# Four-sample embedding tiles, later word gathers, weight rounding moved to the experts, and no two-constant operations on GpSimd in the last network

**Profile.** The page is one execution under the profiler, slowest core; times in us unless marked ns, Lnnn a source line. Parts: engine busy times, 40 slices in busy tenths (PEclk is TensorE's granted clock), DMA queues, the critical chain, the costliest instruction groups (busy, mean ns, idle before and its releaser), DMA issues. The chain is left out here.

```text
span 1557.1 us, 40752 instructions
## 1 busy us (share of the span) xinstructions
PE 1388.8 (89%) x14512; PEld 1185.3 (76%) x14512; DVE 1057.3 (68%) x2399; ACT 964.9 (62%) x3423; POOL 512.8 (33%) x550
## 2 busy tenths in 40 slices
PE   3518999999959999999998999999999999956678
PEld 2417888888749999999997788888888888845545
DVE  5307888888647787777875566667766667645676
ACT  1107999999824454444544677777767777745554
POOL 8303444444422112122120222222222223129945
PEclk9759999999969999999999999999999999988875
DMA  7210000000000000000000000000000000000002
GB/s 231 80 43 27 30 27 27 27 27 27 1 14 15 8 13 13 7 13 7 13 7 1 2 2 1 0 0 0 0 0 0 0 0 0 0 1 0 0 24 72
DMA packets 17380, 29.69 MB, mean 19 GB/s; under 512 B 2737, under 2 KB 7919, under 8 KB 17330
## 3 DMA queue, kind: packets, MB, share of 16 engines
q1 hardware_dynamic: 15794, 26.50, 5.4%
q0 software_dynamic: 1536, 2.53, 0.6%
HBM read 24.07 MB, written 3.74 MB: 18 GB/s over the span
## 5 line engine op out<-in xcount | busy, mean ns | idle before, releaser
L1148 ACT ACTIVATE f_silu<-f_psD 128x228 f32<-128x228 f32 x256 | 92.2, 360 | 192.9 <-PE f_psD L275 191.5
L790 POOL TENSOR_TENSOR a_E<-a_E,a_rinv 114x912 f32<-114x912 f32 x64 | 109.3, 1709 | 283.9 <-DVE a_rinv L830 283.9
L816 DVE TENSOR_REDUCE a_rmax<-a_psS 114x8 f32<-114x912 f32 x128 | 141.7, 1107 | 78.6 <-PE a_psS L522 76.0
L717 ACT ACTIVATE a_E<-a_E,a_exp_scale 114x114 f32<-114x114 f32 x512 | 191.5, 382 | 0.5 <-DVE a_E L822 0.5
L850 DVE TENSOR_TENSOR a_qkT_low<-a_psM,a_qkT_high 128x456 f16<-128x456 f32 (+1 forms) x192 | 118.6, 625 | 62.8 <-ACT a_qkT_high L683 53.0
L1266 DVE TENSOR_TENSOR f_hid<-f_silu,f_psW 128x228 f32<-128x228 f32 x256 | 99.8, 390 | 82.9 <-ACT f_silu L1148 65.9
L790 POOL TENSOR_TENSOR f_x<-f_x,a_rinv 114x912 f32<-114x912 f32 x64 | 108.8, 1709 | 119.5 <-DVE a_rinv L830 119.5
L717 ACT ACTIVATE f_x<-f_x 114x114 f32<-114x114 f32 x512 | 144.0, 288 | 0.0
L273 PE MATMUL f_psU<-f_late_high,f_hid_high 128*114 128x256 bf16 x512 | 141.7, 277 | 1.1 <-DVE H L1286 0.8
L273 PE MATMUL a_psM<-a_xT_high,a_late_high 128*128 128x228 f16 x512 | 136.6, 267 | 3.7 <-DVE a_xT_low L850 3.7
L275 PE MATMUL f_psU<-f_late_high,f_hid_low 128*114 128x256 bf16 x512 | 139.6, 273 | 0.0
(11 more groups left out here) (261 smaller groups left out, 4307.5 us busy)
## 6 DMA issues: line engine op xcount, KB each, us to landing
a_next_piece<-f_late_dram SPq DMA_DIRECT2D x16, 256.0 KB, 2.6
a_after_piece<-a_late_dram SPq DMA_DIRECT2D x16, 256.0 KB, 2.8
f_next_piece<-a_late_dram SPq DMA_DIRECT2D x16, 256.0 KB, 2.6
f_x<-patches_dram SPq DMA_DIRECT2D x11, 333.0 KB, 6.1
out_dram<-H SPq DMA_DIRECT2D x32, 114.0 KB
H<-tok_rows SPq DMA_DIRECT2D x32, 37.0 KB
raw_f_gate<-f_gate_dram SPq DMA_DIRECT2D x1, 768.0 KB, 4.2
raw_f_up<-f_up_dram SPq DMA_DIRECT2D x1, 768.0 KB, 5.7
```

The costliest lines, as they stand in the source:

```text
L717: m = act.activation(E[d][0:S, n, :], E[d][0:S, n, :], ACT.Exp, scale=scale, accum_out=rsum[d][0:S, n:n + 1])
L790: pool.tensor_tensor(E[d][0:S], E[d][0:S], rinv[d][0:S, :].unsqueeze(2).to_broadcast([S, 8, S]), ALU.mult).then_inc(scaled, 1)
L816: dve.tensor_reduce(rmax[d % 2][0:S, :], psS[0:S, :, 0:S], AX.X, ALU.max).then_inc(max_done, 1)
L1148: act.activation(act_s[j % 2][:].rearrange("p s k -> p (s k)"), psD[j % 2][:, 0:PAIR], ACT.Silu).then_inc(silu_done, 1)
```

**Starting point.**

| | before |
|---|---|
| median of three runs | 1557.43 us |
| profiled execution, its own time | 1559.22 us |
| span of its profile | 1557.1 us |
| TensorE busy | 1388.8 us (89%) |
| VectorE busy | 1057.3 us (68%) |
| ScalarE busy | 964.9 us (62%) |
| GpSimd busy | 512.8 us (33%) |
| mean granted TensorE clock | 0.936 |

**Reference program.**

```python
h = concat([cls_token, patches(x) @ W.T + b], axis=1) + pos_embedding      # 32 samples, 1 + 36 rows of 256
h = concat([h, embeddings[x_txt]], axis=1)                                # and 77 words: 114 rows
h = h + attention0(layernorm(h))                                          # 16 heads of 16
h = h + top4_of_64_experts(layernorm(h))                                  # width 32 each, silu
h = h + attention1(layernorm(h))                                          # 16 heads of 64
h = h + quant_ffn(layernorm(h))

def _act_fake_quant(x, clip):    scale = sigmoid(clip) * max(abs(x)) / 127
                                 return clip(round(x / scale), -128, 127) * scale
def _weight_fake_quant(w):       scale = max(abs(w), axis=1) / 127
                                 return clip(round(w / scale), -128, 127) * scale
def quant_ffn(x):                                                         # 256 -> 704 -> 256
    xq = _act_fake_quant(x, clip_x)
    gate, up = xq @ _weight_fake_quant(w_gate).T, xq @ _weight_fake_quant(w_up).T
    return _act_fake_quant(silu(gate) * up, clip_down) @ _weight_fake_quant(w_down).T
```

**Patch.** The embedding works on nine tiles of 128 rows: the first holds patches 32 to 35 (counted from 0) of all samples, each other one 32 patches of four samples. The class rows are made once and stored by themselves. The results go to H in 36 stores of 32 rows, four per tile, and one for the class rows. Only the words of 12 samples are gathered there; those of the other 20 are gathered by GpSimd in the slots of the first attention, two samples a slot. The weights of the quantised network are loaded, measured (VectorE), rounded (ScalarE) and turned (TensorE, in the last slot) in the experts stage. The rows of a normalisation are formed with an operation that takes two tensors and one column. In the first pass of the last network GpSimd only divides, adds the rounding constant and forms two products of six; VectorE clips the turned rows from PSUM, and ScalarE takes the constant off. The biases are laid out on 128 partitions before they are split, the `sel` and `iota` constants are built on ScalarE and TensorE, and each split weight is loaded in one DMA.

```diff
-MADE = 16
+MADE = 14
 DUOS = 4
 BIASES = 2 * D + 1024
 MASKED = -3.0e38
 EPS = 1.0e-5
 TOK_K = 768 // P
-TOK_G = 3
+EARLY = 12
+CHUNK = 768
...
-def run_slots(eng, slot, tail=1):
-    slot(Pair(0))
-    with eng.Fori(0, (NPAIR - 1 - tail) // 2) as i:
-        slot(Pair(1, i))
-        slot(Pair(2, i))
+def run_slots(eng, slot, tail=1, head=1):
+    for n in range(head):
+        slot(Pair(n))
+    with eng.Fori(0, (NPAIR - head - tail) // 2) as i:
+        slot(Pair(head, i))
+        slot(Pair(head + 1, i))
...
+def gather_words(pool, t, H, idx, b):
+    return pool.indirect_dma_start(H[NIMG:S, b, :], None, t["emb"],
+                                   bass.IndirectOffsetOnAxis(ap=idx[:, b:b + 1].bitcast(U32), axis=0))
...
-            dve.tensor_scalar(dst(s), rows_of(self.H, q, s), self.mv[0:S, s, 0:1], self.rstd[0:S, s:s + 1],
-                              ALU.subtract, ALU.mult).then_inc(ready, 1)
-def attention(nc, name, H, c, w, HD, sb, psum, sem, final=None, late=None, room=None):
+            dve.scalar_tensor_tensor(dst(s), rows_of(self.H, q, s), self.mv[0:S, s, 0:1],
+                                     self.rstd[0:S, s:s + 1].to_broadcast([S, D]), ALU.subtract, ALU.mult).then_inc(ready, 1)
...
+            def gather(p, n):
+                b = EARLY + 2 * p.p0 + n
+                if words and p.i is None and b < B:
+                    words[1](pool, b).then_inc(words[0][p.p0 % 2], 16)
+            def gathered(p):
+                if words and p.i is None and 2 <= p.p0 < (B - EARLY) // 2 + 2:
+                    pool.wait_ge(words[0][p.p0 % 2], 32 * (p.p0 // 2))
             norm.root(pool, Pair(0))
             def slot(p):
@@ -797,14 +804,17 @@
                     norm.root(pool, p.shift(1))
                 scale_rows(p, 3, back=True)
                 scale_rows(p, 0)
+                gathered(p)
+                gather(p, 0)
                 if late and not ended(p):
                     split.low(pool, p, late["split"])
                 scale_rows(p, 1)
                 if final and not p.first:
                     final["norm"].root(pool, p.shift(-1))
                 scale_rows(p, 2)
-            run_slots(pool, slot)
+                gather(p, 1)
+            run_slots(pool, slot, head=13 if words else 1)
...
+    banks = Banks(front, front, front, [(k, ("quant", k)) for k in range(2 * ITILES + KC)])
...
+            for dst, src in ((gate_up[:, 0:ITILES], t["f1_gate"]), (gate_up[:, ITILES:2 * ITILES], t["f1_up"]),
+                             (down_rows, t["f1_down"])):
+                sp.dma_start(dst, src).then_inc(f1_in, 16)
...
+                elif use[0] == "quant":
+                    pe.wait_ge(quant_done, use[1] + 1)
+                    src, r, width = quant_tile(use[1])
+                    out = bank[:, :].bitcast(BF16)
+                    for j in range((width + P - 1) // P):
+                        cols = min(P, width - j * P)
+                        m = pe.transpose(out[0:cols, j * P:j * P + r], src[0:r, j * P:j * P + cols], identb[0:r, 0:r])
...
+            def quantize(n):
+                k = n // 2
+                raw, q = (gate_up[:, k], gate_up_q[:, k]) if k < 2 * ITILES else (down_rows[:, k - 2 * ITILES], down_q[:, k - 2 * ITILES])
+                if n % 2 == 0:
+                    act.wait_ge(recip_done, 1)
+                    act.activation(raw, raw, ACT.Identity, bias=c["round"][:, 0:1], scale=wrecip[:, k:k + 1]).then_inc(quant_step, 1)
+                else:
+                    act.wait_ge(quant_step, k + 1)
+                    act.activation(q, raw, ACT.Identity, bias=unround[:, 0:1]).then_inc(quant_done, 1)
...
+                    if p.i is None and p.p0 in (1, 2) and t >= 2:
+                        quantize((p.p0 - 1) * (NT - 2) + t - 2)
...
+            def weight_scales(n):
+                if n == 0:
+                    dve.memset(unround[:], -ROUND)
+                    dve.memset(wrange[:], 1.0).then_inc(range_done, 1)
+                    dve.wait_ge(range_done, 1)
+                    dve.wait_ge(f1_in, 48)
+                if n < 4:
+                    k = ITILES * (n // 2)
+                    r, m = ((P, slice(k, k + ITILES - 1)), (IROWS[-1], slice(k + ITILES - 1, k + ITILES)))[n % 2]
+                    dve.tensor_reduce(wrange[0:r, m], gate_up[0:r, m, :], AX.X, ALU.max, apply_absolute_value=True)
+                elif n == 4:
+                    dve.tensor_reduce(wrange[:, 2 * ITILES:], down_rows, AX.X, ALU.max,
+                                      apply_absolute_value=True).then_inc(range_done, 1)
+                else:
+                    dve.wait_ge(range_done, 2)
+                    dve.tensor_scalar(f1["scale"][:], wrange[:], 1.0 / QMAX, None, ALU.mult).then_inc(range_done, 1)
+                    dve.wait_ge(range_done, 3)
+                    dve.reciprocal(wrecip[:], f1["scale"][:]).then_inc(recip_done, 1)
             def slot(p):
                 for t in range(NT):
+                    if p.first and t >= NT - 6:
+                        weight_scales(t - NT + 6)
...
-        AT_POOL, ON_DVE = 2, (0, 1, 3, 4, 5)
+        ON_POOL, ON_DVE = (1, 4), (0, 2, 3, 5)
...
             def divide(q):
+                x = xr[q.p0 % 2][0:S]
                 if not (q.first or q.p0 == 1 and q.i is None):
                     pool.wait_ge(xT_filled, q.val(1, -1))
-                pool.tensor_tensor(xr[q.p0 % 2][0:S], pair_of(xs, q), spread(qr[0:S, 0:1]), ALU.mult).then_inc(xr_done, 1)
-            def clip(q):
+                pool.tensor_tensor(x, pair_of(xs, q), spread(qr[0:S, 0:1]), ALU.mult).then_inc(xr_done, 1)
+            def round_rows(q):
                 x = xr[q.p0 % 2][0:S]
-                pool.tensor_scalar(x, x, ROUND, ROUND + QMAX, ALU.add, ALU.min).then_inc(xr_done, 1)
-                pool.wait_ge(xr_done, q.val(2, 2))
-                pool.tensor_tensor(pause[:, 1:2], pause[:, 0:1], pause[:, 0:1], ALU.mult)
-                pool.tensor_scalar(x, x, ROUND - QMAX - 1.0, None, ALU.max).then_inc(xq_done, 1)
-            def product(p):
-                pool.wait_ge(sg_done, p.val(M, AT_POOL + 1))
-                pool.wait_ge(ups_done, p.val(1, 1))
-                if ahead(p, 2):
-                    pool.wait_ge(xr_done, p.shift(2).val(2, 1))
-                pool.tensor_tensor(a[:, AT_POOL, columns(p)], ups[p.p0 % 2][:].rearrange("p s k -> p (s k)"),
-                                   sg[AT_POOL][:].rearrange("p s k -> p (s k)"), ALU.mult).then_inc(apool_done, 1)
+                pool.wait_ge(xr_done, q.val(1, 1))
+                pool.tensor_tensor(x, x, spread(c["round"][0:S, 0:1]), ALU.add).then_inc(xq_done, 1)
+            def product(p, m):
+                k = ON_POOL.index(m)
+                pool.wait_ge(sg_done, p.val(M, m + 1))
+                pool.wait_ge(ups_done, p.val(2, k + 1))
+                pool.tensor_tensor(a[:, m, columns(p)], ups[k][p.p0 % 2][:].rearrange("p s k -> p (s k)"),
+                                   sg[m][:].rearrange("p s k -> p (s k)"), ALU.mult).then_inc(apool_done, 1)
             pool.memset(a[IROWS[-1]:P, ITILES - 1, :], 0.0).then_inc(apool_done, 1)
             pool.wait_ge(apool_done, 1)
             pool.wait_ge(xq_done, 1)
             divide(Pair(1))
-            pool.wait_ge(xr_done, 3)
-            clip(Pair(1))
+            round_rows(Pair(1))
             def slot(p):
                 if ahead(p, 2):
                     divide(p.shift(2))
-                product(p)
+                product(p, ON_POOL[0])
                 if ahead(p, 2):
-                    clip(p.shift(2))
+                    round_rows(p.shift(2))
+                product(p, ON_POOL[1])
...
+            def clip(q):
+                k = q.p0 % 2
+                dve.wait_ge(xT_filled, q.val(1, 1))
+                dve.tensor_scalar(xf[k][:], bank[k][:, 0:2 * PAIR], ROUND + QMAX, ROUND - QMAX - 1.0, ALU.min,
+                                  ALU.max).then_inc(xc_done, 1)
...
-            dve.tensor_scalar(x, x, ROUND, ROUND + QMAX, ALU.add, ALU.min).then_inc(xr_done, 1)
-            dve.wait_ge(xr_done, 2)
-            dve.tensor_scalar(x, x, ROUND - QMAX - 1.0, None, ALU.max).then_inc(xq_done, 1)
-            dve.wait_ge(spread_done, 1)
+            dve.tensor_scalar(x, x, ROUND, None, ALU.add).then_inc(xq_done, 1)
+            clip(Pair(0))
...
                 product(p, 0)
-                product(p, 1)
+                product(p, 2)
                 if not p.first:
                     absmax(p.shift(-1))
                 product(p, 3)
-                product(p, 4)
+                if ahead(p, 1):
+                    clip(p.shift(1))
...
-            def up_copy(p):
+            def up_copy(p, m):
+                k = ON_POOL.index(m)
                 if not (p.first or p.p0 == 1 and p.i is None):
-                    act.wait_ge(apool_done, p.val(1, 0))
-                act.activation(ups[p.p0 % 2][:].rearrange("p s k -> p (s k)"), bank[2 + AT_POOL][:, PAIR:2 * PAIR], ACT.Identity,
```

(152 more changed lines are left out.)

251 lines of the change are left out of this document (52 added, 199 removed).

**Predicted.** The prediction took one-engine stores to bound the embedding and GpSimd the last network's first pass. Its terms summed as 1557.4 - 61 (embedding) - 19 (last network) + 12 (costs elsewhere) = 1489 us, range 1470 to 1519.

**After the run.** The kernel now needs 2.4% less time.

The changed kernel takes 1520.68 us (median of four runs, 1518.37 to 1526.43) against 1558.76 us for the kernel before on the same chip: ratio 0.9761, 95% interval 0.9731 to 0.9792. That is 38 us less. The forecast was 1489 us with a range up to 1519. The profiled executions have spans of 1557.1 and 1523.1 us, 34.0 us apart, and every stage can be timed in them. The profiled execution of the changed kernel took 1526.43 us, the longest of its four, with the lowest mean granted clock (0.937 against 0.942 to 0.946 in the others), so what its spans show as lost is rather too much than too little.

A forecast was written before the change was run, and what follows sets the result against it.

The forecast's parts named there:

- The direction: Whole kernel: the changed kernel was forecast faster with chance 0.97, the same 0.01, slower 0.02.
- the stage would end at 44 us: Embedding: spread stores, weight work and 20 gathers moved out; stage ends at 44 us, 61 us less.
- a store of 32 rows would spread over the engines: Embedding stores: 32-row stores use many DMA engines where 37-row ones use about one of 16 at 1.65 us an issue.
- The store's price: Embedding: a 32-row store's issue costs about 0.43 us, 1.7 us per tile, less than its 2.79 us of matmuls.
- The step that failed: Last network's first pass: GpSimd sets the pair's 5.72 us; relieving it gives about 4.6 us a pair, 17 us less.
- Two us for the first pair's clip: Last network's first pass: the first pair's 2.65 us clip on VectorE gets cheaper, 2 us less.
- The costs elsewhere: Outside embedding and last network: 5 us for gathers, 6 us for experts' transposes, 1 us for wider normalisation on VectorE.
- forecast 5: First attention: two gathers on GpSimd delay TensorE by perhaps 0.5 us in each of ten pairs, 5 us more.
- forecast 6: Experts stage: reductions and rounding go to engines with room, but 36 transposes go to TensorE, 6 us more.
- the summed 68: Whole kernel: 61 us less in the embedding, 19 less in the last network, 12 more elsewhere.
- the case in which it ends slower: Stores stay on one engine and attention and experts stall TensorE 3 us in all 32 pairs: 1613 us, chance 0.02.

**Why the prediction was wrong in size, step by step.**

**The direction was right, and the embedding is the main cause of it.** The forecast said that the stage would end at 44 us instead of 105.4, mostly because 37-row stores run on one DMA engine and 32-row ones on many. It ended at 46.0. With stores of 31 rows in the otherwise changed kernel, and the rows left over in 8 small stores behind them, the stage ended at 81.1 us and the kernel took 1556.43 us against 1559.73 before. So 35 us of the stage's 59 hang on those stores: some 29 us on the number of rows in a store, and 6 us on the added small ones. In the profiled spans the other stages gave back 25 of the 59 us, which leaves 34; between the medians the gain is 38. In the kernel before, cutting 37 rows into 32 and 5 alone gave 1545.27 us against 1560.05. The other 24 us of the stage are read from the traces and were not run by themselves: the stores begin at 20 us, where they began at 44 before and at 43 in that split version, and the landing behind the last issue is shorter. In the trace of the kernel before, SyncE issued nothing for 14 us while VectorE split the biases on three partitions; in the changed kernel that wait is gone. The 20 moved gathers are a small part: with all of them back in the embedding the kernel took 1523.97 us against 1520.68, 2 us by ratio and within the noise. That a store of 32 rows would spread over the engines was an assumption of the forecast, which no row of the kernel before shows; the traces of the runs show it. At 32 rows an issue took 0.67 us, a store came with 16 packets under 512 B, and the DMA share was 0.21, with 0.64 in one tenth of a microsecond. At 37 rows it took 1.65 us and at 31 rows 1.43, each with one such packet a store and a share of 0.07, about one engine of 16.

**The store's price was mis-sized, at little cost.** The forecast took 0.43 us for the issue of a 32-row store, as loads had in the stage before, and so let the matmuls set the end, at 44 us. A 32-row store took 0.67 us, and SyncE came to the first one only at 20.2 us, behind the bias rows (4.73 us for three) and small loads (2.25 us for the first). Four stores per tile (2.7 us) keep pace with a tile's matmuls but never catch up, and the issues end at 44.3 us, 10 us after TensorE is done. The stage ended 2 us later than forecast. That it came so close is in part luck: the matmuls were done well before the forecast had them done, and the stores, which it did not let set the end, took up that room.

**The step that failed: the first pass of the last network.** The forecast said that GpSimd set the 5.72 us of a pair of samples in this pass, that every engine would then hold at most 4 us, and that a pair would take 4.6 us, 17 us less in all. The first half holds: GpSimd's work fell to 3.4 us and it waits. The pair nevertheless grew to 6.44 us on average (5.97 in one at the full clock, 6.77 in about half of them), 10.8 us more over the pass, and the stretch from the last normalisation to the end grew from 163.7 to 175.9 us. The sum of each engine's busy time was used as its bound, with no look at the order within the engine. The clip was put into a ring (input, matmuls and turning, clip, rounding off, input), behind the maximum of the pair before, which needs nothing of the ring and takes 1.58 us. That order on VectorE is the cause of the miss: with the maximum moved behind the last product, and nothing else, the pair takes 4.74 us and the kernel 1499.82 us, so the forecast's 4.6 us nearly holds, but only in this order. Even then the stretch from the last normalisation to the end is 151.4 us, 12 less than before and not 19. With the old first pass in the changed kernel it takes 1513.18 us. By ratio the new first pass costs 9 us where 17 were to be gained, by spans 12.

**The clock enlarged the loss.** No term of the forecast was the clock. TensorE's waits of 2.1 us a pair came with a mean granted clock of 0.76 in the slowed pass (from 1381 to 1402 us), against 1.00 in the same stretch with the maximum moved, and twelve matmuls in the ring took 2.46 us at a granted clock of 0.50 instead of 1.35 at 1.00. A pair at the full clock took 5.97 us, about half of them took 6.77, and already the first figure is above the 5.72 before. No run held the clock fixed, so its share of the loss is read from these traces.

**Two us for the first pair's clip did not come.** The forecast took 2 us off for the first pair's clip on VectorE, which took 2.65 us and lost one of its two constants and a step behind it. The form with one constant took 2.65 us again. In both traces the operation runs beside a memset of 3.13 us on GpSimd and ends 0.3 us after it. First the kernel before, then the changed one:

```profile
1398.43 3.13 POOL L1456 MEMSET f_a<- 64x3648 f32 x1 [4.08 <-POOLq L1386]
...
1399.19 2.65 DVE L1490 TENSOR_SCALAR f_xr<-f_xr 114x512 f32<-114x512 f32 x1
1401.88 0.43 DVE L1492 TENSOR_SCALAR f_xr<-f_xr 114x512 f32<-114x512 f32 x1
```

```profile
1352.63 3.13 POOL L1537 MEMSET f_a<- 64x3648 f32 x1 [4.46 <-POOLq L1470]
...
1353.39 2.65 DVE L1577 TENSOR_SCALAR f_xr<-f_xr 114x512 f32<-114x512 f32 x1
```

Right behind the memset, an operation with one constant on the same tile took 0.43 us, so the number of constants is not what costs 2.65 us. That VectorE is held up by GpSimd there is the author's reading of these times and not shown: no run took the memset away.

**The costs elsewhere were of the right kind.** The first attention grew by 2.2 us (forecast 5): its pairs went from 19.3 to 19.5 us on average while gathers were issued in them, and with all gathers in the embedding it was 335.0 us, as before. The experts grew by 8.7 us (forecast 6), most of it in the first slots: VectorE's reductions stand there (1.49 us and 1.61 us the longest), and the second slot took 28.3 us instead of 24.8; another 2.7 us came behind the start of the last slot, where the transposes stand. No run took either away. Together the two terms missed by less than 1 us, the one too high by 2.8 and the other too low by 2.7, so their sum is luck.

**The sum.** Of the 34 us between the summed 68 and the measured 34 in the spans, 31 are in the last network: 28 in the first pass, 2 in the first clip and 1 that is not traced further. The embedding adds 1.6 us and the other stages 1.2. The range ended at 1519 us since it allowed the stores to stay on one engine, but not the pass to get slower; the case in which it ends slower put its stalls into attention and experts, where they did not come.

**What to carry to other kernels.**

Look at the number of partitions of every small DMA that a stage waits for: 32 rows against 31 or 37 made the difference between several engines and one here (a DMA share of 0.21 against 0.07), and cutting 37 rows into 32 and 5 made the stage 16 us shorter although it doubled the stores. When work moves to another engine, its busy sum is only a lower bound; find the ring it joins and what stands ahead of it in that engine's program, and put whatever the ring does not need (here a maximum for later) behind it. Look at the clock of a ring that leaves TensorE idle as well: the granted one was 0.76 here, against 1.00 with the shorter ring.

**What was not expected of the hardware.**

- An SBUF-to-SBUF store of 32 rows of 1 KB costs 0.67 us of issue on SyncE, and one of 32 or 5 rows 0.70 on average, while large loads in the stage before cost 0.43. One store's packets fill about 0.3 us of its 0.67 (DMA share 0.40 from 36.06 to 36.36 us, then 0.00 from 36.40 to 36.66 us), so a cost per store is left beside the transfer.
- With all words gathered in the embedding, the last gather of 32 was issued at 44.49 us and the last store before it, and the stage ended at 50.3: the landing took some 5 us after the gather's issue had ended.
- GpSimd's two clips, add with minimum and maximum alone, took 1.93 and 1.49 us and the addition of a broadcast column 1.04 us for the same 114 x 512 values; GpSimd's work in a pair fell from 5.3 to 3.4 us, but the pair became shorter only when the order on VectorE was changed.
